# Routing of six counted sequences gathered into one argmax, and their layer-norm statistics aggregated on GpSimd

**Profile.** One profiled execution on the slowest core, in us unless ns is written; L12 is line 12 of the kernel. 1 busy time (PEld: TensorE's weight loads), 2 busy tenths in 40 slices (PEclk: granted clock), 3 DMA queues, 4 the chain that ended last, 5 costly groups with the idle time before them and its releaser, 6 DMA issues.

```text
span 523.7 us, 9728 instructions; the slowest of 8 cores (520.6 to 523.7 us)
## 1 busy us (share of the span) xinstructions
PE 470.0 (90%) x3086; PEld 151.7 (29%) x3086; DVE 442.2 (84%) x642; ACT 352.3 (67%) x751; POOL 197.8 (38%) x384
## 2 busy tenths in 40 slices
PE   6889899997999999999999899998989867888975
PEld 2222222231332232223222222221224731121533
DVE  5698999998899998999999899999977548882485
ACT  2038788887888888888887788788876122787221
POOL 5827233714644182345318334711225042110123
PEclk8899999999999999999999999999999898898899
DMA  1423311032013103111420321131000014000000
GB/s 40 99 61 103 84 33 33 17 73 68 1 39 82 39 1 89 41 30 33 110 55 3 80 48 32 24 72 41 3 11 4 1 30 91 3 1 3 2 0 21
DMA packets 25922, 21.00 MB, mean 40 GB/s; under 512 B 8392, under 2 KB 23440, under 8 KB 25872
## 3 DMA queue, kind: packets, MB, share of 16 engines
q1 hardware_dynamic: 24912, 19.59, 15.7%
q10 hardware_dynamic: 960, 0.79, 0.7%
HBM read 4.43 MB, written 0.26 MB: 9 GB/s over the span
## 4 chain that ended last, share of the span: by engine, by line
PE 43%; issue 19%; DVE 12%; POOLq 10%; ACT 6%; POOL 4%; DMA 3%; SPq 2%; DVEq 0%; ACTq 0%
PE ps_pv L1260 16%; PE ps_ring L1240 13%; DVE negmax L1488 8%; ACT prob L1047 5%; PE ps_s L1244 3%; PE ps_ring L1355 3%; POOLq L681 2%; SPq L851 2%; PE ps_ring L1401 2%; POOLq L675 2%; POOL parts L684 1%; DMA qkx<-negT 1%; POOLq L683 1%; PE ps_ring L1368 1%; DVE stats L1507 1%
## 5 line engine op out<-in xcount | busy, mean ns | idle before, releaser
L1488 DVE TENSOR_REDUCE negmax<-ps_s 128x2 f32<-128x1024 f32 x288 | 343.4, 1212 | 31.5 <-PE ps_s L1244 25.7
L1047 ACT ACTIVATE prob<-ps_ring 128x512 f32<-128x512 f32 x576 | 308.2, 604 | 65.8 <-PE ps_ring L1240 60.2
L1240 PE MATMUL ps_ring<-qkx 64*128 64x512 bf16 x576 | 189.3, 389 | 17.9 <-ACT prob L1047 5.8
L1244 PE MATMUL ps_s<-qkx 64*128 64x512 bf16 x576 | 186.6, 389 | 5.0 <-DVE negmax L1488 2.9
L1260 PE MATMUL ps_pv<-prob,vx 128*32 128x512 f32 (+1 forms) x1248 | 157.5, 581 | 4.5 <-ACT prob L1047 1.1
L1240 PEld LDWEIGHTS ps_ring<-qkx 64*128 64x128 bf16 x576 | 42.4, 93 | 187.5 <-issue 77.4
L674 POOL TENSOR_TENSOR negparts<-negmax,one 128x16 bf16<-128x16 f32 (+1 forms) x40 | 8.7, 216 | 192.6 <-DVE negmax L1488 183.5
L1244 PEld LDWEIGHTS ps_s<-qkx 64*128 64x128 bf16 x576 | 40.7, 93 | 13.6 <-DVE negmax L1488 7.2
L1181 PE MATMUL ps_pv<-zeros,identb 128*128 128x512 bf16 x125 | 36.3, 416 | 8.3 <-POOL identb L880 2.6
L1057 ACT ACTIVATE negT<-ps_ring 64x128 bf16<-64x128 bf16 (+1 forms) x38 | 10.3, 270 | 43.9 <-PE ps_ring L1283 43.9
L1260 PEld LDWEIGHTS ps_pv<-prob,vx 128*32 128x32 f32 x1248 | 25.7, 109 | 46.2 <-issue 25.9
(11 more groups left out here) (261 smaller groups left out, 435.0 us busy)
## 6 DMA issues: line engine op xcount, KB each, us to landing
qkx<-parts SPq DMA_DIRECT2D x204, 64.0 KB, 2.0
x_before<-in_x SPq DMA_DIRECT2D x8, 256.0 KB, 3.1
qkx<-negT SPq DMA_DIRECT2D x72, 8.0 KB
w_sb<-in_w SPq DMA_DIRECT2D x2, 512.0 KB
qkx<-zeros SPq DMA_DIRECT2D x28, 32.0 KB, 1.9
qkx<-parts ACTq DMA_DIRECT2D x12, 64.0 KB, 2.1
raw<-in_wd SPq DMA_DIRECT2D x1, 176.0 KB, 3.3
bqk<-in_bk SPq DMA_DIRECT2D x8, 0.1 KB
```

The lines of the kernel that those rows point to most:

```text
L1047: sc.activation(prob[:, b % P_RING, hh, :], ps_side[bank], ACT.Exp).then_inc(copied[bank], 1)
L1240: te.matmul(ps_side[bank], kx[slot][rows, h2, P * kt:P * (kt + 1)], qx[slot][rows, h2, :], start=True, stop=True).then_inc(filled[bank], 1)
L1244: last = te.matmul(out, q, k, start=True, stop=True)
L1488: ve.tensor_reduce(negmax[:, unit % 2, u + 1 - PAIR:u + 1], ps_s[pair_place(unit, u)][:], X, ALU.max, negate=True).then_inc(max_done, 1)
```

**Timings so far.**

| what | value |
|---|---|
| time, median of 3 | 527.49 us (527.14 to 545.65) |
| time of the profiled execution | 525.45 us |
| span of its slowest core | 523.7 us (others from 520.6) |
| TensorE busy | 470.0 us, 90%, 3086 matmuls |
| VectorE busy | 442.2 us, 84%, 642 instructions |
| ScalarE busy | 352.3 us, 67% |
| GpSimd busy | 197.8 us, 38%, 384 instructions |
| chain that ended last | PE 43%; issue 19%; DVE 12%; POOLq 10%; ACT 6%; POOL 4% |
| largest VectorE group | negmax, 288 of 1212 ns, 343.4 us |

**Computes.**

```python
x = x + attn0(layernorm(x))                  # 16 heads of 8
n = layernorm(x)                             # (4096, 128)
probs = softmax(n @ Wr + br); idx = argmax(probs)       # E = 8 experts
mask = one_hot(idx, 8)
pos  = cumsum(mask, axis=0) * mask           # place of the token in its expert
mask = mask * (pos < 4096 // 8)              # capacity
x = x + moe_ffn(n, idx, mask, max(probs))    # relu MLP of the chosen expert
x = x + attn1(layernorm(x))
x = x + fp4_ffn(layernorm(x))                # block quantised gate/up/down
```

**Patch.** The six small operations per unit (top, equal, rank, argmax, and the two of tally) are gone from units 1 to 6. GpSimd writes each of these units' logits to a place of its own in a tile for six units, and a new piece, `others`, makes the same choice and the weighted sum for all six in seven VectorE instructions (on 128x192) at step 65 of unit 7. Beside this, `bn_aggr` (four VectorE instructions for each layer norm) is gone from both norms of units 1 to 6 and the first norm of unit 7; GpSimd forms the mean and variance from the halves that `bn_stats` leaves. Units 0 and 8, and the routing of unit 7, keep their operations.

```diff
-PROJECT_LAST = [(94, ("open",)), (100, ("proj",)), ...
+PROJECT_LAST = [(65, ("others",)), (94, ("open",)), (100, ("proj",)), ...
-ROUTE_BESIDE = [(112, ("stats", 2)), (114, ("ln", 2)), (141, ("top",)),
-                (144, ("equal",)), (146, ("rank",)), (148, ("argmax",)), (150, ("tally",))]
+ROUTE_BESIDE = [(112, ("stats", 2)), (114, ("ln", 2))]
+def pool_aggregates(unit):
+    return OWN < unit < LAST
 # GpSimd, piece "ln"
-                        pool.wait_ge(var_ready, upto("var", unit, n))
-                        gp.tensor_scalar(var_eps[:, n, :], moments[:, n, :, 1], EPS, 0.0, ALU.add, ALU.add)
+                        if pool_aggregates(unit):
+                            mean = moments[:, n, :, 0]
+                            pool.wait_ge(stats_ready, upto("var", unit, n))
+                            gp.tensor_tensor(half_sum[:], stats[:, :, 1], stats[:, :, 4], ALU.add)
+                            gp.tensor_tensor(squared[:], stats[:, :, 2], stats[:, :, 5], ALU.add)
+                            pool.drain()
+                            gp.tensor_scalar(mean, half_sum[:], 0.5, 0.0, ALU.mult, ALU.add)
+                            gp.tensor_scalar(squared[:], squared[:], 1.0 / D, EPS, ALU.mult, ALU.add)
+                            pool.drain()
+                            gp.tensor_tensor(apart[:], stats[:, :, 1], mean, ALU.subtract).then_inc(var_ready, 1)
+                            pool.drain()
+                            gp.tensor_tensor(apart[:], apart[:], apart[:], ALU.mult)
+                            pool.drain()
+                            gp.tensor_tensor(var_eps[:, n, :], squared[:], apart[:], ALU.add)
+                        else:
+                            (as before)
                         pool.drain()
                         gp.tensor_tensor(rstd[:, n, :], var_eps[:, n, :], power[:], ALU.pow)
...
-                            pool.wait_ge(equal_ready, unit)
+                            of_unit = logit_all[:, unit - (OWN + 1), :, :]
-                            gp.tensor_tensor(logit[:], x1_wide[:, :, D:DR], bcast(rstd[:, n, :], E), ALU.mult)
+                            gp.tensor_tensor(of_unit, x1_wide[:, :, D:DR], bcast(rstd[:, n, :], E), ALU.mult)
...
 # VectorE
-                    if kind == "ln":
+                    if kind == "ln" and not pool_aggregates(unit):
...
+                    if kind == "others":
+                        dve.wait_ge(logits_ready, others)
+                        ve.tensor_reduce(top_all[:], logit_all[:], X, ALU.max)
+                        dve.drain()
+                        ve.tensor_tensor(mask_all[:], logit_all[:], bcast(top_all[:], E), ALU.is_equal)
+                        dve.drain()
+                        every = behind[:].unsqueeze(1).to_broadcast([P, others, NT, E])
+                        ve.tensor_tensor(mask_all[:], mask_all[:], every, ALU.mult)
+                        dve.drain()
+                        ve.tensor_reduce(first_all[:], mask_all[:], X, ALU.max)
+                        dve.drain()
+                        ve.tensor_tensor(mask_all[:], every, bcast(first_all[:], E), ALU.is_equal)
+                        dve.drain()
+                        counts = earlier_sb[:, OWN + 1:LAST - 1].unsqueeze(2).to_broadcast([P, others, NT * E])
+                        ve.tensor_tensor(mask_all[...], mask_all[...], counts, ALU.mult)
+                        dve.drain()
+                        ve.tensor_reduce(tally[...], mask_all[...], X, ALU.add)
```

More of the change, by code:

```diff
@@ L75 @@
 PROJECT = [(100, ("proj",))]
-PROJECT_LAST = [(94, ("open",)), (100, ("proj",)), (101, ("logits",)), (101, ("square",)), (102, ("deviation",))]
+PROJECT_LAST = [(65, ("others",)), (94, ("open",)), (100, ("proj",)), (101, ("logits",)), (101, ("square",)), (102, ("deviation",))]
 PROJECT_BESIDE = [(104, ("proj", 0)), (108, ("proj", 1))]
@@ L322, in scalar_rounds, with routed_upto @@
     return tile_at(step, 0) is None and (step > 0 or unit == OWN)
+def routed_upto(unit):
+    return 1 if unit == OWN else 2
+def pool_aggregates(unit):
+    return OWN < unit < LAST
 def folded(unit):
@@ L452, in two_layers @@
         moments = sb("moments", [P, 4, NT, 2])
+        half_sum, squared, apart = (sb(n, [P, NT]) for n in ("half_sum", "squared", "apart"))
         var_eps = sb("var_eps", [P, 4, NT])
@@ L463, in two_layers @@
         logit = sb("logit", [P, NT, E])
+        others = LAST - 1 - (OWN + 1)
+        logit_all = sb("logit_all", [P, others, NT, E])
+        mask_all = sb("mask_all", [P, others, NT, E])
+        top_all, first_all = (sb(f"{n}_all", [P, others, NT]) for n in ("top", "first"))
         foldT = sb("foldT", [P, 2 * P])
@@ L919, in _ @@
                             wait_copied(pool, *XN_READER[piece, unit])
-                        pool.wait_ge(var_ready, upto("var", unit, n))
-                        gp.tensor_scalar(var_eps[:, n, :], moments[:, n, :, 1], EPS, 0.0, ALU.add, ALU.add)
+                        if pool_aggregates(unit):
[13 more added lines that the diff above has]
+                        else:
+                            pool.wait_ge(var_ready, upto("var", unit, n))
+                            gp.tensor_scalar(var_eps[:, n, :], moments[:, n, :, 1], EPS, 0.0, ALU.add, ALU.add)
                         pool.drain()
@@ L929, in _ @@
                         if n == 2 and folded(unit):
-                            pool.wait_ge(equal_ready, unit)
+                            of_unit = logit_all[:, unit - (OWN + 1), :, :]
                             pool.drain()
-                            gp.tensor_tensor(logit[:], x1_wide[:, :, D:DR], bcast(rstd[:, n, :], E), ALU.mult)
+                            gp.tensor_tensor(of_unit, x1_wide[:, :, D:DR], bcast(rstd[:, n, :], E), ALU.mult)
                             pool.drain()
-                            gp.tensor_tensor(logit[:], logit[:], br_sb[:].unsqueeze(1).to_broadcast([P, NT, E]),
+                            gp.tensor_tensor(of_unit, of_unit, br_sb[:].unsqueeze(1).to_broadcast([P, NT, E]),
                                              ALU.add).then_inc(logits_ready, 1)
@@ L1479, in _ @@
             ve.memset(negparts[:], 0.0)
-            ve.memset(tally[:], 0.0)
             for step in STEPS:
@@ L1581, in _ @@
                               .then_inc(ps_copied, 1)
+                    if kind == "others":
[12 more added lines that the diff above has]
+                        counts = earlier_sb[:, OWN + 1:LAST - 1].unsqueeze(2).to_broadcast([P, others, NT * E])
+                        ve.tensor_tensor(mask_all[:].rearrange("p u t e -> p u (t e)"),
+                                         mask_all[:].rearrange("p u t e -> p u (t e)"), counts, ALU.mult)
+                        dve.drain()
+                        ve.tensor_reduce(tally[:].rearrange("p t e -> p (t e)"),
+                                         mask_all[:].rearrange("p u t e -> p (t e) u"), X, ALU.add)
                     if kind == "top":
[L1584 to L1587, removed]
+                        wait_copied(dve, ("logits",), unit)
                         ve.tensor_reduce(top[:], logit[:], X, ALU.max).then_inc(top_ready, 1)
@@ L1596, in _ @@
                     if kind == "equal":
-                        dve.wait_ge(top_ready, unit + 1)
+                        dve.wait_ge(top_ready, routed_upto(unit))
                         ve.tensor_tensor(equal[:], logit[:], bcast(top[:], E), ALU.is_equal).then_inc(equal_ready, 1)
                     if kind == "rank":
-                        dve.wait_ge(equal_ready, unit + 1)
+                        dve.wait_ge(equal_ready, routed_upto(unit))
                         ve.tensor_tensor(rank[:], equal[:], behind[:], ALU.mult).then_inc(rank_ready, 1)
                     if kind == "argmax":
-                        dve.wait_ge(rank_ready, unit + 1)
+                        dve.wait_ge(rank_ready, routed_upto(unit))
                         ve.tensor_reduce(first[:], rank[:], X, ALU.max).then_inc(where_ready, 1)
                     if kind == "tally":
-                        dve.wait_ge(where_ready, unit + 1)
+                        dve.wait_ge(where_ready, routed_upto(unit))
                         chosen = bcast(first[:], E)
```

**Effect.** New time over old: 1.0044, so close to no change.

The kernel after takes 528.60 us, the median of 20 runs, against 526.53 us for the kernel before in 20 runs. The ratio is 1.0044, with a 95% interval of 1.0024 to 1.0064: slower by 0.4%, some 2.3 us, and clear of noise.

The account below looks back on a forecast made before the run. It took TensorE and VectorE as both close to their limit, TensorE tighter in one unit, neither saturated in the next. Sum: 527.5 - 2 + 0.7, about 526.2 us, range 522.5 to 528.8 us.

Parts of the forecast that it names:

- two terms of the sum: Whole kernel: about 2 us gained from work removed from VectorE, and 0.7 us lost at unit 3's late norm.
- gain of 0.3 us per unit: Units 1 to 6: time regained from the aggregations and looser units, 0.3 us per unit, about 2 us in all.
- 1.4 us per unit: VectorE, per unit: estimated work removed, about 1.8 us as recorded, 1.4 us as neighbours overlap.
- looser units: Units where neither TensorE nor VectorE is saturated, with about 3 us of idle TensorE each; something was to come back.
- the aggregations: VectorE, per unit: two removed aggregations of 0.37 us, 0.74 us together; something was to come back there.
- GpSimd's longer chain: GpSimd, each norm: six more small operations, up to 2.2 us, cancelled by starting earlier where it waited 2.35 us.
- term for unit 3: Unit 3's late-placed norm: TensorE already waited 1.6 us for its result, so 0.7 us was added.
- The exception: Unit 3, where the norm is placed late and the cancelling on GpSimd was said not to hold; 0.7 us.
- gathered routing: Run-out: seven added VectorE instructions, an estimated 2.5 us, where no maximum waits behind them; counted as nothing.
- strongest counter-case: Seven units: GpSimd's chain delays splits, TensorE waits 0.5 us more in each, about 530 us; no chance of its own.

**Why the prediction was wrong.**

The main cause: the change made the kernel slower by a ratio of 1.0044, some 2.3 us (medians 528.60 and 526.53 us), where 1.3 us faster was forecast, because one layer norm of thirteen, the first of the fourth sequence (unit 3; a unit is the attention of one sequence, 64 steps), is placed late, so that TensorE already waited 1.61 us for it. Aggregating its statistics on GpSimd made that wait 3.25 us, and on five of eight cores TensorE's granted clock fell behind it. With this norm alone put back on VectorE the kernel took 525.72 us beside 525.28 for the kernel before, a ratio of 1.0003 (0.9987 to 1.0018), and with this norm alone moved to GpSimd it took 528.12 us, 1.0063 (1.0043 to 1.0083).

- **The sign was wrong through two terms of the sum, a gain that hardly came and a loss that was too small.** The prediction took 2 us off for VectorE's lighter load and added 0.7 us for unit 3.
- **The gain of 0.3 us per unit was the wrong step on the VectorE side.** VectorE's busy time fell by 1.03 and 0.95 us in two stretches of 46 us, for the 1.4 us per unit that were estimated; of the 7.1 us over the span (442.2 to 435.1), 2.4 lie in the run-out after the last scores, where nothing waited for them. And what fell away in the units gave no time back: a unit from one output transpose to the one 64 steps later took 46.10 us before (224.42 to 270.52) and 46.09 after (227.80 to 273.89). In these steps TensorE, with 45.53 us of busy time in 46, set the pace. Nor was VectorE what the looser units waited for: over four and a half units TensorE waited 1.39 us for VectorE's maxima before and 0.24 after, but 1.37 and 2.50 us for ScalarE's exponentials, and 4.86 and 4.73 us in all. The prediction had this reason in hand, since the maximum behind a routing operation waited 0.21 us for scores, and still credited the aggregations and the looser units with 2 us. In the mean of the cores the four and a half units behind the loss gained 0.3 us in all (206.3 to 206.0 us). Another 0.45 us was gained before 59 us, ahead of the first output transpose, in a part that the forecast did not look at. The Trainium skill, Perfetto Trace Analysis, Optimizing Scalar/DVE Operations, says that grouping work into larger operations can help throughput if the engine is saturated. By that condition the trace agrees: VectorE waited 25.7 us for scores before the change, so it was not saturated, and the grouped routing alone gained nothing that can be measured.
- **GpSimd's longer chain was said to cancel against its earlier start, by an average wait of 2.35 us per norm. The average hid that GpSimd had been waiting for only some of the norms.** From 100 to 380 us the kernel before has eleven norms, and GpSimd waited 14.1 us for VectorE's aggregation at six of them; after, it waited 6.1 us at four of eleven for the statistics. At the other five before, unit 3's first norm among them, GpSimd was busy or just free, and its chain grew by nearly the full length. In four of these five that did no harm, since no wait of TensorE for normalised values was recorded there; only at unit 3's first norm did TensorE already wait for the result. There GpSimd was splitting maxima and scaling the expert inputs until 123.5 us, and the aggregation of VectorE had ended at 122.52, so the earlier start was worth nothing and the whole 1.63 us of seven small operations for one went into TensorE's wait.
- **The term for unit 3 was mis-sized: 0.7 us forecast, 1.64 us on every core and up to 4.2 on the slowest.** The exception was named for the right reason, then put at less than half without one. By the prediction's own figure, six operations more at 222 ns and about 0.16 us of issue, it was up to 2.2 us.
- **The fall of the clock was left out altogether.** Behind the 3.25 us wait one core ran from 130 to 135 us at 0.50 and four at 0.66 to 0.76, and their stretch is 52.5 to 53.6 us instead of 51.1. With the wait filled by thirteen multiplications of constants the clock stayed at 1.00 on all cores, the stretch was 51.0 us on all, and the kernel took 526.08 us, a ratio of 1.0028 (1.0011 to 1.0044). The Trainium skill, TensorE: Matmul & The Clock Gate, Part 1, says that TensorE's clock is gated to half, 1.2 GHz, once it has been idle. The trace agrees on core 0, with 0.50 granted behind 3.25 us without a matmul and 1.00 behind 1.61 us, but the length of one wait does not settle it: three cores kept 1.00 behind the same 3.25 us, and with unit 3's norm back on VectorE two cores fell to 0.66 and 0.67 near 290 us, behind a wait of 1.4 us.
- **The gathered routing was judged rightly.** It was counted as free, and with it alone the kernel took 525.25 us, a ratio of 0.9996 (0.9979 to 1.0013); the run-out was 22.45 us with and without it. Its seven VectorE instructions took about 0.36 us each, the last 0.50.
- **The strongest counter-case had the right family and the wrong place.** It spread a delay of GpSimd's chain over seven units and over the splits of maxima and of queries and keys, for 530 us. TensorE's waits for split maxima hardly moved (two from 100 to 380 us, 1.5 us before and 1.6 after on core 0). The loss was in one norm, in one stretch of 50 us.

**What to carry to other kernels.**

Before work is moved from a busy engine to an idle one, look at each instance in the schedule, not at the average: moved work is free where the receiving engine was waiting, and costs its full length where a consumer already waits for the receiver. A wait on TensorE that is seen in the trace before the change is the place to look first, and its price is not only the added time but also what the clock does behind it. VectorE at 43.36 of 46 us busy is not the limit if its maxima wait for scores; the time from one unit to the next shows that at once.

**What the runs showed of the hardware.**

- The same wait of 3.25 us led to different clocks on different cores. In the kernel after, the row from 130 to 135 us was 0.50 on one core, 0.66 to 0.76 on four and 1.00 on three; with the one norm alone on GpSimd it was 0.50 on five, 0.66 on two and 1.00 on one. After a wait of 1.6 us no core showed a fall in this row, in three kernels. But in one of these three, with unit 3's norm back on VectorE, two cores showed 0.67 and 0.66 from 290 to 295 us behind a wait of 1.4 us, and six with the same wait showed 1.00. What picks the core was not tried.
- At the lower level everything tied to TensorE slows: on core 0 VectorE's busy time from 130 to 135 us fell from 4.25 to 2.73 us and ScalarE's from 3.83 to 2.71.
- On GpSimd an operation on 128x4 took 0.20 us, one on 128x16 took 0.22 and the power on 128x4 took 1.02, so seven tiny operations for one cost 1.63 us although they touch four elements per partition.
- On VectorE two operations on 128x32 took 2.62 and 1.68 us on core 0 in the run-out of the kernel before, and about 0.18 us in the units. What held them was not tried.
